# A perceiver layer in one program: semaphores cleared once, maxima units moved within a step, fewer filler products

## The edit

Three things. `Pools` gets a `home`: a pool that has one takes its semaphores from it and clears nothing at its end. The outermost pool is the home of the pools around attention and of those of mixer, router and experts, so that their semaphores are cleared with its own at the end of the program; only the pool inside `attend` still clears and meets at a barrier when attention ends. The 16 maxima units of a head all come right behind the scores of a step, by two tables, in place of two places in a step (behind the scores, and at the step's end), and likewise on VectorE; `minus_max` comes in step 12 of a head in place of step 11 (13 as before where the next head begins a group). The mixer's first two fillers shrink from 14 and 5 products to 8 and 4.

```diff
--- before.py
+++ after.py
@@ -46,14 +46,14 @@
 
-    def __init__(self, nc, ctx):
-        self.nc, self.ctx, self.sems = nc, ctx, []
-        ctx.callback(self.clear)
+    def __init__(self, nc, ctx, home=None):
+        self.nc, self.ctx, self.sems, self.home = nc, ctx, [], home
+        if home is None:
+            ctx.callback(self.clear)
 
     def clear(self):
-        if self.sems:
-            self.nc.clear_and_free_semaphores(self.sems)
-            self.nc.all_engine_barrier()
+        self.nc.clear_and_free_semaphores(self.sems)
+        self.nc.all_engine_barrier()
 
     def sb(self, name, shape, dt=F32):
         return self.ctx.enter_context(self.nc.sbuf_tensor(name, shape, dt))
@@ -62,6 +62,8 @@
         return self.ctx.enter_context(self.nc.psum_tensor(name, shape, F32))
 
     def sem(self, name):
+        if self.home is not None:
+            return self.home.sem(name)
         self.sems.append(self.nc.alloc_semaphore(name))
         return self.sems[-1]
 
@@ -271,14 +273,16 @@
         def keys_in(b):
             return min(BK, KEYS - b * BK)
 
-        def max_units(u, half, new_group):
-
-            at = 2 * u + half
-            return [m for m in range(MXU) if (m * 7 // 4 if new_group else m * 3 // 2) == at]
+        MAX_AT = (0, 1, 1, 2, 3, 4, 5, 5, 6, 7, 8, 9, 9, 10, 11, 12)
+        FIRST_AT = (1, 1, 2, 3, 4, 5, 5, 6, 7, 8, 9, 9, 10, 11, 12, 13)
+
+        def max_units(u, new_group):
+
+            return [m for m, t in enumerate(FIRST_AT if new_group else MAX_AT) if t == u]
 
         def max_steps(new_group):
 
-            return (13, 14, 15) if new_group else (11, 13, 14)
+            return (13, 14, 15) if new_group else (12, 13, 14)
 
         at = lambda k, lag: (k - lag) // 2 if k is not None and k >= lag and (k - lag) % 2 == 0 and (k - lag) // 2 < NB else None
         SQ, RED, NORM, TURN, HIGH, LOW = 2, 3, 6, 7, 8, 9
@@ -779,7 +783,7 @@
                         if ahead:
                             if u == rows_turned:
                                 max_rows(n + 1, (h + 1) % G)
-                            for m in max_units(u, 0, new_group):
+                            for m in max_units(u, new_group):
                                 row_max(n + 1, m)
                         t = h * UN + u
                         if more:
@@ -789,11 +793,8 @@
                                 turned_low(turned_at(t, 2))
                             dca_dve(t)
                             output_dve(t)
-                        if ahead:
-                            for m in max_units(u, 1, new_group):
-                                row_max(n + 1, m)
-                            if u == all_known:
-                                minus_max(n + 1)
+                        if ahead and u == all_known:
+                            minus_max(n + 1)
                         if n and u == 10:
                             head_sums(n - 1, (h - 1) % G)
                         if h == 0 and u == 11:
@@ -1159,7 +1160,7 @@
                         unit_of = lambda m: max_unit(g, h + 1, n + 1, m) if h + 1 < G else max_unit(g + 1, 0, n + 1, m)
                         ahead = more or h + 1 < G
                         new_group = h == G - 1
-                        for m in max_units(u, 0, new_group) if ahead else ():
+                        for m in max_units(u, new_group) if ahead else ():
                             unit_of(m)
                         if more and half_at(t) is not None:
                             project(g + 1, half_at(t), False)
@@ -1181,8 +1182,6 @@
                             fold(n - 1, (h - 1) % G)
                         if u == max_steps(new_group)[1] and ahead:
                             turn_max(n + 1)
-                        for m in max_units(u, 1, new_group) if ahead else ():
-                            unit_of(m)
 
             pe.wait_ge(s["ident_done"], 1)
             pe.wait_ge(s["xn_ready"], QT)
@@ -1278,7 +1277,7 @@
 def mixer(nc, io, keep, acs_scr):
 
     with ExitStack() as ctx:
-        p = Pools(nc, ctx)
+        p = Pools(nc, ctx, keep.home)
         stat = p.sb("u_stat", [P, QT, 6])
         aggr = p.sb("u_aggr", [P, QT, 2])
         ur = p.sb("u_rstd", [P, QT])
@@ -1659,12 +1658,12 @@
                     last = pe.transpose(ps_a[i][:, (k % 4) * P:(k % 4 + 1) * P], keep.xc[:, cols(k, c)], keep.ident[:])
                 last.then_inc(s["xt_ps"], 1)
 
-            keep_busy(pe, keep, ps_x[2], 14)
+            keep_busy(pe, keep, ps_x[2], 8)
             pe.wait_ge(s["wd_in"], 16)
             for c in range(MC):
                 last = pe.transpose(ps_a[0][:, c * NH:(c + 1) * NH], wdt[:, c * P:(c + 1) * P], keep.ident[0:NH, 0:NH])
             last.then_inc(s["wdT_ps"], 1)
-            keep_busy(pe, keep, ps_x[2], 5)
+            keep_busy(pe, keep, ps_x[2], 4)
             pe.wait_ge(s["un_ready"], QT)
             for c in range(MC):
                 for t in range(QT):
@@ -2237,6 +2236,7 @@
     with ExitStack() as ctx:
         p = Pools(nc, ctx)
         keep = Keep()
+        keep.home = p
         keep.ident = p.sb("ident", [P, P])
         keep.cTh = p.sb("ctx_T_hi", [P, KC, LK], F32R)
         keep.cTl = p.sb("ctx_T_lo", [P, KC, LK], F32R)
@@ -2254,14 +2254,14 @@
         d_scr = nc.dram_tensor("queries_scratch", [P, NG * LQ], F32).ap()
         acs_scr = nc.dram_tensor("cumsum_scratch", [NCH, NH * P], F32).ap()
         with ExitStack() as actx:
-            a = Pools(nc, actx)
+            a = Pools(nc, actx, p)
             keep.d_out, keep.wo_in, keep.xb_in = (a.sem(n) for n in ("d_out", "wo_in", "xb_in"))
             keep.fold = a.sb("fold", [P, HD])
             keep.knw = a.sb("kn_w", [P, 1])
             keep.knb = a.sb("kn_b", [P, 1])
             keep.ctxT = a.sb("attn_T", [P, NG * LQ])
             with ExitStack() as cctx:
-                c = Pools(nc, cctx)
+                c = Pools(nc, cctx, p)
                 keep.vnew = c.sb("v_new", [P, LK // P, P])
                 keep.wg = c.sb("w_group", [P, 2, KC, G * 2 * HD], F32R)
                 keep.bg = c.sb("b_group", [P, G * HD])
@@ -2269,14 +2269,14 @@
                 keep.wg_in, keep.q_in = c.sem("wg_in"), [c.sem(f"q_in{h}") for h in range(G)]
                 attend(nc, io, keep, q_scr, w_scr, b_scr, d_scr)
         with ExitStack() as fctx:
-            f = Pools(nc, fctx)
+            f = Pools(nc, fctx, p)
 
             rows_of = lambda i: [f.sb(f"{name}_rows_{i}", shape) for name, shape in (("gate", [P, FT, DM]), ("up", [P, FT, DM]), ("down", [P, MC, FI]))]
             first = rows_of(0)
             keep.mu, keep.mu_in = f.sb("mask_up_rows", [P, MC, FG, GS]), f.sem("mu_in")
             keep.w_in = {(n, j): f.sem(f"{n}_in{j}") for n in "gud" for j in range(2)}
             with ExitStack() as mctx:
-                m = Pools(nc, mctx)
+                m = Pools(nc, mctx, p)
                 keep.zs = m.sb("z_gate", [P, CT * LQ])
                 keep.xc = m.sb("x_conv", [P, XT * LQ])
                 keep.dt = m.sb("dt", [P, QT, NH])
```

## What the kernel has to compute

```python
x = x + xattn(layernorm(x), ctx_1024)     # q, k normalised per head
x = x + mixer(layernorm(x))
x = x + experts(layernorm(x))

# xattn, per head
s = einsum('bhqd,bhkd->bhqk', q, k) * SCALE
ctx = softmax(s) @ v            # 4080 keys
ctx = ctx + softmax(q k_dca) @ v_dca      # 16 keys
out = ctx @ Wo + bo

# mixer
z, xBC, dt = split(u @ W_in.T)
xBC = silu(causal_conv1d(xBC)); dt = softplus(dt + dt_bias)
y = ssd(x, dt, A, B, C, D)      # two chunks of 128
out = (rmsnorm(y * silu(z)) * norm_weight) @ W_out.T

# experts
w = top8(softmax(x @ gate_w.T)) # 64 experts in 8 groups
xg = x + softmax_in_group(w) @ mask_up_w
d = (silu(xg @ gate_g) * (xg @ up_g)) @ down_g
out = sum_g(weight_g * d_g)
```

## The kernel as it stood

| | |
|---|---|
| time, median of 3 | 762.68 us (762.41 to 764.03) |
| time of the profiled execution | 765.06 us |
| its span in the trace | 763.3 us |
| mean granted TensorE clock | 0.945 |
| TensorE products busy | 679.0 us (89% of the span) |
| VectorE busy | 501.2 us (66%) |
| ScalarE busy | 369.1 us (48%) |
| GpSimd busy | 287.3 us (38%) |

### Its profile

The page is one execution under the profiler, slowest core; times in us unless marked ns, Lnnn a source line. Parts: engine busy times, 40 slices in busy tenths (PEclk is TensorE's granted clock), DMA queues, the critical chain, the costliest instruction groups (busy, mean ns, idle before and its releaser), DMA issues. The chain is left out here.

```text
span 763.3 us, 13907 instructions
## 1 busy us (share of the span) xinstructions
PE 679.0 (89%) x5313; PEld 529.1 (69%) x5313; DVE 501.2 (66%) x922; ACT 369.1 (48%) x695; POOL 287.3 (38%) x230
## 2 busy tenths in 40 slices
PE   4885699988999889999799898989888889999997
PEld 2774377764677656787555565589745789999986
DVE  4777557866677766778568973326943547677774
ACT  2455145655556655566555555206721534444441
POOL 1375147855586755778554643310001000000000
PEclk9996599999999999999899999979999899999999
DMA  9462822324322135322077451133400304453300
GB/s 256 114 241 67 183 53 61 70 45 103 88 66 65 43 82 123 72 57 54 21 178 193 108 156 56 3 140 113 120 1 24 100 20 143 135 145 130 115 1 27
DMA packets 49086, 71.97 MB, mean 94 GB/s; under 512 B 18414, under 2 KB 30110, under 8 KB 48894
## 3 DMA queue, kind: packets, MB, share of 16 engines
q1 hardware_dynamic: 43710, 64.81, 32.1%
q10 hardware_dynamic: 5312, 6.29, 3.2%
HBM read 40.79 MB, written 5.00 MB: 60 GB/s over the span
## 5 line engine op out<-in xcount | busy, mean ns | idle before, releaser
L536 POOL TENSOR_TENSOR probs_room<-probs_room 128x512 f32<-128x512 f32 x128 | 167.5, 1326 | 149.0 <-PE ps_o L1131 126.4
L635 ACT ACTIVATE probs_room<-ps_e 128x512 f32<-128x512 f32 x256 | 149.5, 599 | 128.1 <-PE ps_e L1111 121.9
L737 DVE TENSOR_REDUCE row_max<-ps_m 128x1 f32<-128x512 f32 (+1 forms) x256 | 169.8, 684 | 58.8 <-PE ps_m L1082 56.3
L1082 PE MATMUL ps_m<-k_stack,q_group 96*128 96x512 f32 (+1 forms) x256 | 118.3, 472 | 14.4 <-DVE row_max L737 9.4
L1111 PE MATMUL ps_e<-q_group,k_stack 99*128 99x256 f32 x512 | 111.0, 304 | 4.0 <-DVE q_group L751 1.8
L1111 PEld LDWEIGHTS ps_e<-q_group,k_stack 99*128 99x128 f32 x512 | 90.9, 197 | 27.6 <-issue 12.1
L507 POOL TENSOR_TENSOR k_rstd<-k_var,minus_half 128x16 f32<-128x16 f32 x32 | 93.8, 2931 | 2.5
L1082 PEld LDWEIGHTS ps_m<-k_stack,q_group 96*128 96x128 f32 x256 | 50.2, 200 | 43.8 <-DVE row_max L737 21.5
L1131 PE MATMUL ps_o<-probs_room,ones_hd 128*32 128x256 f32 x512 | 52.5, 399 | 0.4 <-POOL probs_room L536 0.4
L1121 PE MATMUL ps_o<-probs_room,v_new 128*32 128x256 f32 x512 | 41.5, 419 | 0.0
L971 PE MATMUL ps_kt<-w_group,ctx_T_hi 128*128 128x256 f32 x216 | 39.6, 286 | 0.0
(11 more groups left out here) (357 smaller groups left out, 1429.0 us busy)
## 6 DMA issues: line engine op xcount, KB each, us to landing
k_stack<-k_T_hi SPq DMA_DIRECT2D x128, 128.0 KB, 2.4
k_stack<-k_T_lo SPq DMA_DIRECT2D x64, 128.0 KB, 2.4
down_rows<-L_ffn_down_proj_w SPq DMA_DIRECT2D x8, 704.0 KB
v<-ctx SPq DMA_DIRECT2D x8, 512.0 KB, 5.3
gate_rows<-L_ffn_gate_proj_w SPq DMA_DIRECT2D x8, 512.0 KB, 3.9
up_rows<-L_ffn_up_proj_w SPq DMA_DIRECT2D x8, 512.0 KB, 5.3
x<-L_attn_W_in ACTq DMA_DIRECT2D x14, 256.0 KB, 3.3
w_scratch<-k_stack SPq DMA_DIRECT2D x1, 2048.0 KB, 8.9
```

Of the source, the lines that this page charges most:

```text
L536: pool.tensor_tensor(prs[:, pair % 2, :], probs(n * UN + 2 * j), probs(n * UN + 2 * j + 1), ALU.add).then_inc(s["pair_ready"], 1)
L635: act.activation(probs(i), ps_e[u % 2][:], ACT.Exp).then_inc(s["p_ready"], 1)
L737: dve.reduce_max(mx[:, t, kb:kb + 1], ps_m[u % 2][:, 0:keys_in(kb)], AX.X).then_inc(s["mx_ready"], 1)
L1082: pe.matmul(ps_m[u % 2][:, 0:m], qg[0:3 * HD, h, t * P:(t + 1) * P], kst[h % 2][0:3 * HD, kb * BK:kb * BK + m], start=True, stop=True).the ...
```

## Expected

The prediction took the time as the sum of five stages run one after another, with gaps paid in full. Gains of 4.9 us (seams), 2.2 us (fillers) and 1.5 us (maxima) sum to 8.6 us: 754.1 us, range 749.5 to 759.5.

## Timing with the edit

The kernel now needs 0.56% more time.

The kernel became slower: 766.39 us (median of 20, 762.93 to 769.73) against 762.61 us (median of 20, 757.35 to 769.36). The ratio is 1.0056, 95% interval 1.0035 to 1.0078, about 4.3 us. The profiled execution after took 769.73 us, its span in the trace is 768.0 us; before 765.06 and 763.3 us. Single executions of one kernel lie up to 12 us apart, so a difference of two single traces counts only where it has a cause that both show.

The account below looks back on a forecast made before the run.

Parts of the forecast that it names:

- maxima term: In attention, asking for scores earlier, with their maxima ahead of VectorE's projection work, cuts TensorE's waits: 1.5 us gained.
- The rival that the prediction named: In attention, early maxima delay next group's projection and next head's scores' row: 0.8 us lost per head, about 767 us; slower 0.04.
- The filler term: At the mixer's head, fewer filler products shorten TensorE's path before u is turned: 2.2 us gained, after 0.7 us taken back.
- The seam term: Between stages and behind the last store, seven clears with barriers go, 0.7 us each: 4.9 us gained.

## Review

### Why the prediction was wrong

**What made it slower.** The forecast was 754.1 us, and the kernel took 766.39 us. What made it slower is the maxima part, the new places of the 16 units that make the next head's maxima. Alone it takes the kernel from 759.54 to 765.52 us, ratio 1.0073 (1.0047 to 1.0099); the change without it is level, 0.9989 (0.9962 to 1.0017). And it is the shift of units by a step, with `minus_max` a step later: with each unit in its old step, but still right behind the scores, the ratio is 0.9971 (0.9944 to 0.9998). The cost shows as time in which TensorE stands still, most of it waiting for VectorE. Between the first scores of head 0 and those of head 15 TensorE stands still for 28.1 to 29.1 us in four traces with the old schedule, for 34.6 and 36.4 us in two with the new one, and for 30.6 us with the units in their old steps.

**How a step costs time.** The three rows that TensorE needs for the next head come from the last of its maxima, by way of `minus_max` and its two parts. The last maximum taken during head 14, with what VectorE does until the rows are turned, in the timeline before:

```profile
454.65 0.68 DVE L737 TENSOR_REDUCE row_max<-ps_m 128x1 f32<-128x496 f32 x1
...
455.36 0.17 DVE L742 TENSOR_REDUCE minus_max<-row_max 128x2 f32<-128x16 f32 x1
455.57 0.17 DVE L744 CAST minus_max_parts<-minus_max 128x2 fp32r<-128x2 f32 x1
...
455.77 0.16 DVE L746 TENSOR_TENSOR minus_max_parts<-minus_max,minus_max_parts 128x2 fp32r<-128x2 f32 x1
...
456.25 0.38 PE L1088 MATMUL ps_m<-ident,minus_max_parts 128*3 128x128 f32 x2
```

And after:

```profile
459.31 1.26 DVE L741 TENSOR_REDUCE row_max<-ps_m 128x1 f32<-128x496 f32 x2 [1.54 <-PE ps_m L1083]
...
460.48 0.68 DVE L736 TENSOR_TENSOR ctx_T_lo<-ps_kv,ctx_T_hi 128x512 fp32r<-128x512 f32 x1
...
461.07 0.68 DVE L870 TENSOR_REDUCE k_var<-ps_kt 128x32 f32<-128x512 f32 x1
461.79 0.69 DVE L871 TENSOR_TENSOR k_centred<-ps_kt,k_var 128x512 f32<-128x512 f32 x1
461.82 2.48 POOL L540 TENSOR_TENSOR probs_room<-probs_room 128x512 f32<-128x512 f32 x2 [3.69 <-PE ps_o L1132]
462.40 0.16 DVE L746 TENSOR_REDUCE minus_max<-row_max 128x2 f32<-128x16 f32 x1
462.59 0.52 DVE L748 CAST minus_max_parts<-minus_max 128x2 fp32r<-128x2 f32 x1
463.14 1.18 DVE L750 TENSOR_TENSOR minus_max_parts<-minus_max,minus_max_parts 128x2 fp32r<-128x2 f32 x1
464.38 0.38 PE L1089 MATMUL ps_m<-ident,minus_max_parts 128*3 128x128 f32 x2 [2.72 <-DVE minus_max_parts L750]
```

The maxima themselves are known at 455.33 and 460.57 us. Before, the rows' parts are ready 0.6 us later. After, VectorE first does three pieces of that step's other work (2.0 us), and starts `minus_max` 1.8 us after the last maximum; by then GpSimd is in its additions, and two tiny operations that took 0.17 and 0.16 us take 0.52 and 1.18 us. The parts are ready 3.75 us after the last maximum, and TensorE stands still for 2.72 us. Head 14 is the extreme: in the heads before it the parts are ready 0.6 to 1.1 us after the last maximum, about as before, and in heads 1, 4, 5, 8 and 9 TensorE waits 0.4 to 0.6 us for them, as that maximum now comes a step later and the turn in the same step as before. Over the whole span this wait went from 1.5 us (once) to 6.9 us (7 times); with the units in their old steps it was 1.5 us again. Turning the rows a step later does not cure it: that kernel took 765.49 us, and the wait stood at the next head's first scores instead (10.2 us in 15 waits).

The Trainium skill, "SBUF — State Buffer", section "SBUF: two separate sides", says that VectorE and GpSimd share one pair of ports as an exclusive lock, and names VectorE's operations with two SBUF inputs among those that want it against a GpSimd operation that reads SBUF; the operation with two SBUF inputs is the one that went from 0.16 to 1.18 us, and it ended at 464.32 us, when GpSimd's additions ended (464.30), so the trace agrees.

**The step that failed: the maxima term, wrong in sign.** The prediction counted 1.5 us of gain, since TensorE waited 9.4 us for maxima and would ask for them earlier; the waits given back by a shorter way from the last maximum to its turn were named and taken as the smaller. Measured alone, the part costs about 5.5 us. The wait for maxima did fall, to 5.9 us. But the wait for the rows' parts rose by 5.4 us and that for VectorE's product `x`, the normalised keys of the next group, by 4.3 us (5.2 to 9.5). In each of heads 3, 7 and 11, the three ahead of a new group, TensorE stood 2.7 us for this `x`, where it had stood 0.8 us before. No wait for the parts falls into these heads, whose `minus_max` kept its step. Their wait for `x` is 2.35 us each with the units in their old steps too, so most of it comes from the place right behind the scores, ahead of VectorE's projection work, and not from the step. The nine ordinary heads of the first three groups became 6.0 us shorter, heads 3, 7 and 11 6.5 us longer and the three of the last group 4.3 us longer. Part of the first two figures is the clock, whose stretches at the lower level fell in other heads; of TensorE's idle time, the nine lost about 0.7 us, and the three and three gained 3.8 and 3.9 us. How much of the loss is the late `minus_max` and how much the units that moved to other steps was not told apart.

The rival that the prediction named, a late row for the next head and a delayed projection, is the right mechanism. It was given 4%, without working out where `minus_max` comes in VectorE's order. Its price, 0.8 us in each of 16 heads, was the wrong shape: the nine ordinary heads lost a little idle time, and the six others gained it. That its 767 us came near the measured 766.39 us is luck: it set 12.8 us of loss against 8.6 us of gain, and neither was there in that size.

**The filler term was read off one unlucky execution.** For fewer fillers at the mixer's head the prediction counted 2.2 us. The 28 passes (14 products) of the trace before ran at the lower level of the clock (6.11 us; 3.36 us in a later trace of the same fillers), and the stretch from the mixer's first statistics to the turn of u took 7.49 us there, but 4.75 us in two other traces with the same 14 and 5 products. In the five traces with 8 and 4 products it took 4.01 or 4.02 us three times and 4.70 or 4.71 us twice, so fewer fillers are worth 0.7 us or nothing. Alone they made the kernel slower, 1.0050 (1.0019 to 1.0081).

**The seam term was right in mechanism and a third too large.** It took 0.7 us for each of seven clears with barriers, 4.9 us. The traces show 0.83, 1.22 and 0.61 us at the three seams, ahead of mixer, router and experts, and 0.42 us at the end, 3.1 us, and the eight traces agree on each within 0.02 us. So a clear with its barrier is worth 0.42 us (two fewer, 0.83 us) or 0.61 us (two fewer, 1.22 us, and one fewer) at a seam and 0.21 us at the end of the program (two fewer, 0.42 us). Yet shared semaphores as the only change did not shorten the program: 1.0017 (0.9986 to 1.0049).

**What took the seams' and fillers' gain back** is not shown, and the clock is the likely place. The mean granted clock over all executions fell, from 0.952 before to 0.949 with the semaphores alone, 0.947 with fewer fillers alone, and 0.946 after the whole change. As time at the lower level (1.2 in place of 2.4 GHz, so twice the missing share of the execution's time) that is 73, 77, 81 and 82 us. A microsecond at the lower level costs TensorE-bound work at most half of one, as the fillers show (6.11 against 3.36 us), so up to 4 us with fewer fillers and up to 2 us with the semaphores alone. That is enough for the first and, with the width of its interval, for the second. But the parts do not add up: with shared semaphores and fewer fillers together the clock was 0.950 (77 us at the lower level) and the ratio 0.9989, where the two alone give 1.0017 and 1.0050. The loss of the maxima part is not of this kind: alone it had a clock of 0.951 (75 us). Which idle stretch lowers the clock, and whether the shorter seams do it, stays open. In single traces the low stretches also differ in parts of attention that have the same code.

### What to carry to other kernels

Before work is moved between steps of a hand-ordered schedule, look for the last link of its chain in the order of the engine that finishes it: a reduction put "one step later" also lands behind all that the step holds, and a wait elsewhere of a few microseconds is no measure of the gain. A schedule can take waits out of some heads and put longer ones into others, where other work shares the steps, so sum by kind of head. And do not price fillers or idle time by one trace: ask first at which clock that stretch ran, and whether another execution shows the same.

### What the runs showed of the hardware that was not expected

Two operations on VectorE over 128 rows of 2 elements take 0.17 us, and 0.52 and 1.18 us while GpSimd adds 128x512 tiles. The clock scatters from execution to execution of one program: at the start it rose at 13.2 us in one trace and at 19.0 us in another, with the same code up to there, and the 16 matmul records of the queries, which begin at 14.2 us, took 7.10 us in a trace with the early rise and 9.19 us in one with a late rise; head 0 was ready at 84.6 to 84.8 us in the three traces with an early rise and at 86.5 to 87.3 us in the five with a late one.
